# Attention sandwich on eight cores: first-norm apply on one engine, later zeroing, fewer fillers, a halved last store, new orders

## What was changed

LN1's apply runs on DVE for all four parts. Pool's first zeroing of `QS` waits until two tiles have been normalised. The three fillers ahead of the first K/V projection go. The last unit's finishing step and its store are each cut in two halves of 128 columns, the second store on ACT's queue. All the order tables and the bank string are new; the entries shown are those of the start and of the tail.

```diff
 PE_AT = {
...
-    "transpose_x": dict(enumerate([-1000, -999, -997, -996], 0)),
-    "project_kv": dict(enumerate([-1000, -998, -995, 301], 0)),
-    "project_q": dict(enumerate([-1000, -998, -996, -993], 0)),
-    "turn_v": dict(enumerate([-999, 101, 300, 700], 0)),
+    "transpose_x": dict(enumerate([-1000, -999, -998, -997], 0)),
+    "project_kv": dict(enumerate([-1000, -998, -997, -993], 0)),
+    "project_q": dict(enumerate([-1000, -998, -995, -994], 0)),
+    "turn_v": dict(enumerate([-999, -996, 200, 901], 0)),
...
-    "out_project": dict(enumerate([1000, 2200, 3400, 7900, 7903, 7904, 7906, 7906], 0)),
-    "turn_x2": dict(enumerate([1500, 2900, 4600, 7905, 7906, 7906, 7907, 7908], 0)),
-    "ffn": dict(enumerate([1900, 3100, 7300, 7906, 7906, 7907, 7908, 7908], 0)),
+    "out_project": dict(enumerate([1100, 2100, 3400, 6100, 7900, 7902, 7903, 7905], 0)),
+    "turn_x2": dict(enumerate([1700, 3000, 5000, 7901, 7903, 7905, 7906, 7907], 0)),
+    "ffn": dict(enumerate([2900, 6700, 7904, 7905, 7906, 7906, 7907, 7907], 0)),
 }
 DVE_AT = {
     "ln1_stats": dict(enumerate([-1000, -999, -999, -998], 0)),
     "ln1_var": dict(enumerate([-1000, -999, -999, -996], 0)),
-    "ln1_apply": dict(enumerate([-1000, -997], 0)),
+    "ln1_apply": dict(enumerate([-1000, -997, -996, -995], 0)),
     "low_k": dict(enumerate([-998], 0)),
-    "low_q": dict(enumerate([-995], 0)),
+    "low_q": dict(enumerate([-996], 0)),
     "sum_wf": dict(enumerate([-996], 0)),
     "wo_rows": dict(enumerate([-994], 0)),
     "wf_rows": dict(enumerate([-995], 0)),
...
 POOL_AT = {
-    "ln1_rstd": dict(enumerate([-1000, -999, -999, -998], 0)),
-    "neg_mean": dict(enumerate([-999, -996, 301, 700], 0)),
-    "ln1_apply": dict(enumerate([-999, -998], 2)),
-    "low_k": dict(enumerate([-998, 100, 300], 1)),
-    "low_q": dict(enumerate([-998, 301, 701], 1)),
-    "ones_k": dict(enumerate([-995], 1)),
-    "zero_q": dict(enumerate([-1000, -998, -997, -996], 0)),
-    "split_max": dict(enumerate([-998, -995, 400, 1000, 1502, 1900, 2101, 2300], 0)),
+    "ln1_rstd": dict(enumerate([-1000, -999, -999, -999], 0)),
+    "neg_mean": dict(enumerate([-998, -998, 700, 701], 0)),
+    "ln1_apply": {},
+    "low_k": dict(enumerate([-998, -996, 700], 1)),
+    "low_q": dict(enumerate([-997, 300, 701], 1)),
+    "ones_k": dict(enumerate([-999], 1)),
+    "zero_q": dict(enumerate([-1000, -999, -998, -998], 0)),
+    "split_max": dict(enumerate([-997, 0, 700, 1100, 1500, 1901, 2100, 2201], 0)),
...
 SP_AT = {
-    "stack_high_k": dict(enumerate([0, 4, 5, 8], 0)),
-    "stack_low_k": dict(enumerate([0, 3, 7, 9], 0)),
-    "stack_high_q": dict(enumerate([0, 2, 6, 8], 0)),
-    "stack_low_q": dict(enumerate([0, 2, 8, 10], 0)),
-    "stack2_high_q": dict(enumerate([1], 0)),
+    "stack_high_k": dict(enumerate([0, 2, 4, 9], 0)),
+    "stack_low_k": dict(enumerate([1, 3, 7, 7], 0)),
+    "stack_high_q": dict(enumerate([0, 4, 5, 6], 0)),
+    "stack_low_q": dict(enumerate([1, 4, 5, 8], 0)),
+    "stack2_high_q": dict(enumerate([2], 0)),
     "stack2_low_q": dict(enumerate([0], 0)),
-    "stack_m": dict(enumerate([4, 5, 9, 10, 10, 10, 10, 10], 0)),
-    "store_out": dict(enumerate([10, 10, 10, 10, 10, 10, 10, 10], 0)),
+    "stack_m": dict(enumerate([4, 4, 7, 9, 9, 9, 9, 10], 0)),
+    "store_out": dict(enumerate([9, 10, 10, 10, 10, 10, 10, 10], 0)),
 }
...
-KEEP_AT = {'transpose_x': {0: 12}, 'project_kv': {0: 3}}
+KEEP_AT = {'transpose_x': {0: 12}}
...
+            def store_half():
+
+                sp.wait_ge(half_out_ready, 1)
+                b, qt = UNIT_AT[UNITS - 1]
+                sp.dma_start(out_v[:, b, qt, 0:P], outb[:, UNITS - 1, 0:P]).then_inc(out_stored, 16)
...
                 for u in at(SP_AT, "store_out", place):
-                    store_out(u)
-            sp.wait_ge(out_stored, 16 * UNITS)
+                    if u < UNITS - 1:
+                        store_out(u)
+                    else:
+                        store_half()
+            sp.wait_ge(out_stored, 16 * (UNITS + 1))
...
+            b, qt = UNIT_AT[UNITS - 1]
+            act.wait_ge(last_out_ready, UNITS - min(DVE_AT["finish_last"]))
+            act.dma_start(out_v[:, b, qt, P:D], outb[:, UNITS - 1, P:D]).then_inc(out_stored, 16)
...
             def finish_last(u):
                 dve.wait_ge(ln4.rstd_done, u + 1)
-                nc.vector.scalar_tensor_tensor(outb[:, u, :], bank("ffn", u)[:, 0:D], ln4.rstd[:, u:u + 1],
-                                               tsum[:, u, :], ALU.mult, ALU.add).then_inc(last_out_ready, 1)
+                if u < UNITS - 1:
+                    nc.vector.scalar_tensor_tensor(outb[:, u, :], bank("ffn", u)[:, 0:D], ln4.rstd[:, u:u + 1],
+                                                   tsum[:, u, :], ALU.mult, ALU.add).then_inc(last_out_ready, 1)
+                else:
+                    for ready, c in ((half_out_ready, 0), (last_out_ready, 1)):
+                        nc.vector.scalar_tensor_tensor(outb[:, u, P * c:P * (c + 1)], bank("ffn", u)[:, P * c:P * (c + 1)],
+                                                       ln4.rstd[:, u:u + 1], tsum[:, u, P * c:P * (c + 1)], ALU.mult,
+                                                       ALU.add).then_inc(ready, 1)
...
             def zero_q(i):
 
+                if i == 0:
+
+                    pool.wait_ge(xhat_dve, 2)
                 nc.gpsimd.memset(QS[:, 1, ZERO_HEADS * i:ZERO_HEADS * (i + 1)].bitcast(F32), 0.0).then_inc(q_zeroed[1], 1)
```

More of the change, by code:

```diff
@@ L18 @@
 PE_AT = {
-    "max_tile": dict(enumerate([-997, -997, -997, -997, -996, -996, -996, -996, -993, -993, -993, -993, -992, -992, 100, 103,
[5 rows of a table removed]
-    "turn_m": dict(enumerate([-994, 102, 1001, 2201, 3401, 5001, 6101, 6701], 0)),
-    "pv": dict(enumerate([302, 1100, 1100, 2300, 2300, 2600, 3700, 3700, 4100, 4300, 5000, 5500, 5700, 6100, 6700, 6700,
-        7300, 7900, 7900, 7903], 0)),
-    "transpose_x": dict(enumerate([-1000, -999, -997, -996], 0)),
-    "project_kv": dict(enumerate([-1000, -998, -995, 301], 0)),
@@ L30 @@
-    "project_q": dict(enumerate([-1000, -998, -996, -993], 0)),
-    "turn_v": dict(enumerate([-999, 101, 300, 700], 0)),
-    "wf_means": dict(enumerate([100], 0)),
-    "turn_o": dict(enumerate([600, 1500, 2901, 4600, 7300, 7301, 7902, 7904], 0)),
-    "turn_o_normed": dict(enumerate([700, 1900, 3101, 5001, 7901, 7901, 7904, 7905], 0)),
-    "out_project": dict(enumerate([1000, 2200, 3400, 7900, 7903, 7904, 7906, 7906], 0)),
-    "turn_x2": dict(enumerate([1500, 2900, 4600, 7905, 7906, 7906, 7907, 7908], 0)),
@@ L37 @@
-    "ffn": dict(enumerate([1900, 3100, 7300, 7906, 7906, 7907, 7908, 7908], 0)),
+    "max_tile": dict(enumerate([-996, -996, -996, -996, -994, -994, -994, -994, -994, -994, -992, 100, 200, 201, 300, 300,
[5 rows of a table added]
+    "turn_m": dict(enumerate([-994, 300, 1101, 2301, 3700, 5002, 6101, 6701], 0)),
+    "pv": dict(enumerate([301, 1102, 1102, 2300, 2302, 2302, 3700, 3900, 4200, 4500, 5002, 5400, 5700, 6101, 7300, 7300,
+        7300, 7900, 7900, 7902], 0)),
+    "transpose_x": dict(enumerate([-1000, -999, -998, -997], 0)),
@@ new lines @@
+    "project_kv": dict(enumerate([-1000, -998, -997, -993], 0)),
+    "project_q": dict(enumerate([-1000, -998, -995, -994], 0)),
+    "turn_v": dict(enumerate([-999, -996, 200, 901], 0)),
+    "wf_means": dict(enumerate([300], 0)),
+    "turn_o": dict(enumerate([600, 1400, 2900, 5001, 6700, 7900, 7901, 7903], 0)),
+    "turn_o_normed": dict(enumerate([900, 1701, 3001, 5002, 7300, 7901, 7902, 7904], 0)),
+    "out_project": dict(enumerate([1100, 2100, 3400, 6100, 7900, 7902, 7903, 7905], 0)),
+    "turn_x2": dict(enumerate([1700, 3000, 5000, 7901, 7903, 7905, 7906, 7907], 0)),
@@ L54 @@
-    "scale_f": dict(enumerate([2300, 3300], 0)),
+    "copy_mT": dict(enumerate([-992, 301, 1100, 2300, 3500, 5000, 6101, 6600], 0)),
+    "copy_xT": dict(enumerate([-1000, -998, -997, -995], 0)),
+    "high_k": dict(enumerate([-999, -996, -994, 300], 0)),
+    "high_q": dict(enumerate([-999, -995, -993, -991], 0)),
+    "keep_v": dict(enumerate([-1000, -997, -993, -991], 0)),
+    "keep_q": dict(enumerate([-994, -993, -992], 1)),
+    "take_v": dict(enumerate([-998, -993, 301, 1101], 0)),
+    "copy_o": dict(enumerate([301, 1102, 2301, 4500, 6101, 7300, 7800, 7902], 0)),
@@ new lines @@
+    "copy_oT": dict(enumerate([800, 1700, 3001, 5100, 7300, 7901, 7902], 0)),
+    "ln2_squares": dict(enumerate([1100, 2100, 3700, 6100, 7900, 7903, 7904], 0)),
+    "ln2_scale": dict(enumerate([1101, 2300, 3900], 0)),
+    "ln3_squares": dict(enumerate([2200, 4200, 6100, 7902, 7903, 7905, 7905, 7907], 0)),
+    "copy_x2T": dict(enumerate([1600, 3000, 5000, 7903, 7904, 7905, 7906], 0)),
+    "ln4_squares": dict(enumerate([2900, 7900, 7904, 7905, 7906, 7906, 7907], 0)),
+    "scale_f": dict(enumerate([3001, 7902], 0)),
@@ L64 @@
     "wf_rows": dict(enumerate([-995], 0)),
[L65 to L72, removed]
+    "wf_columns": dict(enumerate([2900], 0)),
```

(42 more changed lines are left out.)

## The program it belongs to

```python
def block(x, Wq, Wk, Wv, Wo, weight, disha):
    x = x + layernorm(attn(layernorm(x), Wq, Wk, Wv, Wo))
    x = x + layernorm(ffn(layernorm(x), weight, disha))
    return x

def attn(x, Wq, Wk, Wv, Wo):          # causal, H = 16, KVH = 4, DH = 16
    q, k, v = heads(x @ Wq.T), heads(x @ Wk.T), heads(x @ Wv.T)
    k, v = repeat(k, 4), repeat(v, 4)
    scores = q @ k.T * DH ** -0.5 + causal
    return merge(softmax(scores) @ v) @ Wo.T

def ffn(x, weight, disha):            # disha: 64 x 256
    pooled = x.reshape(..., 4, 64).sum(axis=-2)
    return x @ weight.T + pooled @ disha
```

## Where the time went without the edit

| what | value |
|---|---|
| time, median of 3 runs | 105.6 us (105.58 to 105.79) |
| time of the profiled execution | 105.84 us |
| its span, slowest core (all cores) | 104.1 us (103.5 to 104.1) |
| PE (TensorE matmul) busy | 95.2 us, 91% |
| DVE (VectorE) busy | 78.3 us, 75% |
| ACT (ScalarE) busy | 77.2 us, 74% |
| POOL (GpSimd) busy | 63.7 us, 61% |
| chain that ended last | PE 62%, POOL 12%, DMA 7%, ACT 6% |

### Profiler output for the unedited kernel

How to read it: one execution, slowest core, us unless ns; L and a number is a source line. 1 busy time by engine, 2 the same in 40 slices (tenths; PEclk the granted TensorE clock), 3 DMA queues, 4 the chain that set the end, 5 groups by cost and what they waited for, 6 DMA issues and landing times.

```text
span 104.1 us, 2227 instructions; the slowest of 8 cores (103.5 to 104.1 us)
## 1 busy us (share of the span) xinstructions
PE 95.2 (91%) x598; PEld 56.0 (54%) x598; DVE 78.3 (75%) x328; ACT 77.2 (74%) x186; POOL 63.7 (61%) x133
## 2 busy tenths in 40 slices
PE   4979797997999999999999999999999999999910
PEld 1336586875754645664366442754453646688800
DVE  3376998999799999999998668987982220458471
ACT  3933535344777877999799899999998999678810
POOL 7853999995579279615783226510651849268870
PEclk9999999999999999999999999999999999999999
DMA  1997356532235810200000000000000110000132
GB/s 51 276 213 216 105 172 204 158 111 72 50 137 153 303 31 3 101 6 6 0 0 0 0 13 0 3 0 6 6 9 0 57 50 0 0 6 6 70 126 101
DMA packets 8219, 7.34 MB, mean 71 GB/s; under 512 B 784, under 2 KB 7952, under 8 KB 8208
## 3 DMA queue, kind: packets, MB, share of 16 engines
q1 hardware_dynamic: 7920, 6.95, 22.5%
q10 hardware_dynamic: 288, 0.26, 0.7%
HBM read 2.10 MB, written 1.05 MB: 30 GB/s over the span
## 4 chain that ended last, share of the span: by engine, by line
PE 62%; POOL 12%; DMA 7%; ACT 6%; issue 4%; SPq 4%; DVE 1%; POOLq 1%; ACTq 0%
PE ps_bank L632 18%; PE ps_bank L616 12%; PE ps_bank L598 10%; PE ps_bank L659 7%; DMA x_sb<-x 6%; POOL xhat L1052 5%; PE ps_bank L677 4%; PE ps_bank L641 4%; POOL ln_rstd L1030 3%; ACT PT L772 3%; ACT ln_squares L791 3%; DMA KS<-k_split 2%; PE ps_bank L649 2%; SPq L364 2%; PE ps_bank L607 1%
## 5 line engine op out<-in xcount | busy, mean ns | idle before, releaser
L902 DVE CUSTOM_DVE_ANT_0 masked_scores<-ps_bank,causal 128x128 bf16<-128x128 f32 (+3 forms) x128 | 54.1, 487 | 5.0 <-PE ps_bank L598 4.5
L772 ACT ACTIVATE PT<-ps_bank 128x512 f32<-128x512 f32 x80 | 42.2, 605 | 2.0 <-PE ps_bank L616 1.3
L1099 POOL TENSOR_SCALAR_AFFINE_SELECT PT<-PT 128x512 f32<-128x512 f32 x32 | 19.6, 635 | 12.9 <-ACT PT L772 12.8
L598 PE MATMUL ps_bank<-KS,QS 64*128 64x128 f32 (+3 forms) x128 | 22.4, 353 | 1.1 <-DMA KS<-k_split 0.5
L616 PE MATMUL ps_bank<-QS,KS 64*128 64x512 f32 x80 | 20.8, 434 | 0.0
L632 PE MATMUL ps_bank<-PT,V 128*32 128x512 f32 x160 | 20.3, 601 | 0.1
L598 PEld LDWEIGHTS ps_bank<-KS,QS 64*128 64x128 f32 x128 | 13.3, 185 | 8.8 <-DVE m_raw L902 3.3
L616 PEld LDWEIGHTS ps_bank<-QS,KS 64*128 64x128 f32 x80 | 10.5, 184 | 5.9 <-DVE m_raw L902 1.9
L1030 POOL TENSOR_TENSOR ln_rstd<-ln_veps,powexp 128x1 f32<-128x1 f32 (+1 forms) x20 | 11.7, 586 | 1.7 <-POOL ln_veps L1036 0.2
L902 DVE DVE_READ_ACCUMULATOR2_ANT m_raw<- 128x1 f32 x128 | 10.7, 83 | 0.0
L911 DVE RECIPROCAL rz<-ps_bank 128x16 f32<-128x16 f32 x8 | 2.0, 256 | 9.5 <-PE ps_bank L641 9.5
(11 more groups left out here) (84 smaller groups left out, 130.2 us busy)
## 6 DMA issues: line engine op xcount, KB each, us to landing
QS<-q_split SPq DMA_DIRECT2D x9, 256.0 KB, 2.6
block_out<-xhat SPq DMA_DIRECT2D x8, 128.0 KB, 1.9
x_sb<-x SPq DMA_DIRECT2D x7, 128.0 KB, 5.7
KS<-k_split SPq DMA_DIRECT2D x12, 64.0 KB, 2.1
QS<-q_split SPq DMA_DIRECT2D x6, 128.0 KB, 2.2
wout_sb<-wout SPq DMA_DIRECT2D x1, 512.0 KB, 6.2
wqkv_sb<-wqkv SPq DMA_DIRECT2D x1, 256.0 KB, 3.7
x_sb<-x ACTq DMA_DIRECT2D x1, 128.0 KB, 2.8
```

Source lines behind the costliest of these rows:

```text
L598: last = nc.tensor.matmul(bank("max", n)[:, w * i:w * (i + 1)], QS[row:row + TILE, b, s, P * qt:P * (qt + 1)], KS[row:row + TILE, b, s % T ...
L772: nc.scalar.activation(PT[:, s % RING, :], bank("s", s)[:], ACT.Exp).then_inc(exp_done, 1)
L902: nc.vector.tensor_tensor_reduce(out=masked_scores[:, done % 3, 0:w], in0=bank("max", n)[:, w * i:w * (i + 1)], in1=causal[:, S - w:S], sc ...
L1099: nc.gpsimd.affine_select(out=v, in_=v, compare_op=ALU.is_ge, fill=0.0, base=0, pattern=[[0, HG], [1, P]], channel_multiplier=-1).then_inc ...
```

## On the chip

Run time went up by 3.6%.

The changed kernel is slower: 109.83 us median against 105.69 us beside it on the same chip, a ratio of 1.0355 with a 95% interval of 1.0292 to 1.0418. Medians are over all executions, while the ratios leave out slow ones, here one of 115.85 us of the kernel before and the one of 110.54 us of the changed kernel, so the two medians don't divide to the ratio. In it six cores have a mean clock of TensorE under 0.98; in the other three, of 108.89 to 110.36 us, it is five to seven cores.

The account below looks back on a forecast made before the run. TensorE was taken to bound the kernel from about 26 to 97 us. Gap gain 1.0 to 1.5, start 0 to 0.3, last store 0 to 0.1, less 0.3 for VectorE: 1.0 us off 105.6, thus 104.6 us, between 103.6 and 105.8.

Parts of the forecast that it names:

- Pool's load leaves the chain, and the projections move into TensorE's early gaps: Before about 26 us: with Pool free, later projections run in TensorE's early gaps, winning 1.0 to 1.5 us.
- VectorE pays 0.72 us a pair of applies and starts its maxima about 1 us later: At the start: normalising a pair takes VectorE 0.72 us, Pool 3.09; maxima about 1 us later, perhaps 0.3 us lost.
- VectorE's slack after 57 us takes the delay back: VectorE, nearly full up to 57 us, has slack in later slices; perhaps 0.3 us was counted for its later start.
- The strongest way to the other side: First half and middle: VectorE's later start reaches every exponential, new orders add a wait; 106.3 us, slower at 0.18.
- Fillers and the first pair: Before the first K/V projection: 0.82 us of fillers and 0.61 us of first-pair excess go; 0 to 0.3 us won.
- The halved last store: At the end: the last finishing step, 0.48 us, becomes two halves with two stores; 0 to 0.1 us won.

## Review

### Why the prediction was wrong

The prediction was 104.6 us, faster by 1 us; the kernel took 109.83 us beside 105.69, slower by 3.55% (2.9 to 4.2). By the middles of its terms the sum was 1.15 us rather than 1.0, which changes nothing here. The main cause: on the slowest cores VectorE's first maximum starts at 19.63 us instead of 16.76 (core by core 1.6 to 2.8 us later), because Pool's memsets, moved to 12.8 to 17.6 us, stretch VectorE's last applies and its weight centring by 2.3 us; TensorE then waits for maxima in 20 to 24 us, and on six of eight cores its clock falls to half for 3 to 7 us. With the same applies and the other new orders, but with K's ones preset at 6.4 to 7.0 us and the last three zeroings of Q behind the low half of the third part's K, so that no memset meets this work, the first maximum starts on average 0.3 us later than before and the kernel took 106.52 us, 0.9% (0.4 to 1.4) above the kernel before.

- **Pool's load leaves the chain, and the projections move into TensorE's early gaps: right.** Pool's two pairs of applies (3.09 us for the first) are gone, the second part's low K is made at 15.14 us instead of 18.57, and TensorE is busy 8.0 of the 8 us from 12 to 20 us, where it was 6.9. With the memsets out of VectorE's way, core 0 was busy 13.59 of the 14 us from 12 to 26 us against 12.85 before, and its first score started at 24.66 us against 25.66.
- **VectorE pays 0.72 us a pair of applies and starts its maxima about 1 us later, which takes perhaps 0.3 us off the gain: this is the step that failed.** 0.72 us is the price beside an idle Pool. The prediction had the other price before it, 1.33 us for the pair under a memset, and counted only that this one collision goes. It did not ask where the memsets of a freed Pool would land. They landed on the fourth pair (1.70 us) and on the centring of the FFN weight's rows (1.97 us for 0.61). Instead of 1 us the delay was 1.6 to 2.8 us; without these collisions it was 0.3 us. What it cost was some 2 us even on the cores whose clock did not fall.
- **VectorE's slack after 57 us takes the delay back: wrong.** The delay bites long before, at 20 to 24 us, where TensorE waits for VectorE's maxima. Cores that kept their clock span 105.6 and 106.1 us, some 2 us more than the 103.5 to 104.1 us of before; with the memsets out of the way, seven cores are back at 103.9 to 104.8 us.
- **The clock was missing from the sum.** The page before showed it at full in every slice, and nothing was set aside for its fall. The slowest core, at 0.50 from 22.4 to 29.3 us, spans 108.7 us, 2.6 to 3.1 us more than the two cores that kept it. With two filler matmuls ahead of each of six maximum tiles in this stretch the clock stayed at full on all cores though VectorE was as late, so the fall hangs on how little TensorE has to do there; the fillers cost more than they saved (110.96 us). The Trainium skill, "TensorE: Matmul & The Clock Gate", section "What's actually happening", says that the array's default is the throttled clock and that activity releases it. The trace agrees in this: 0.50 on six of eight cores without the fillers, 1.00 on all eight with them.
- **The strongest way to the other side was named, a later VectorE and a new wait, but priced at 106.3 us.** That is 0.7 us over the kernel before. The delay alone cost some 2 us, and nothing was in it for the clock.
- **Fillers and the first pair: nearly nothing, as said.** With the three fillers ahead of the first K/V projection put back the kernel took 109.60 us, no difference that can be measured. The first pair of applies did fall from 1.33 to 0.73 us.
- **The halved last store: 0 to 0.1 us was said.** From the start of the last finishing step to the end of the span it is 2.6 us (106.12 to 108.7) against 2.8 us before (101.31 to 104.1); no run measured it by itself.
- **Why there was no gain even with the memsets out of the way.** The chain of core 0 then ends on another engine. From 91 us on it runs over Pool's small steps of the tail's norms:

```profile
99.60 0.28 POOL ln_veps L1084
...
99.95 0.54 POOL ln_rstd L1054
...
101.16 0.35 DVE xhat L956
```

Core 0 of the kernel before reaches its last finishing step at 101.11 us, by a chain that is TensorE's up to 97.2 us. So the microsecond that the first score gained was given back by the end. Which of the new orders in the tail does it was not tried.

That the applies on VectorE alone are enough, in the orders of the kernel before, is shown by that kernel with this one part: 110.26 us. There the Wo centring met Pool's low half of Q and a memset, 2.31 us for 0.62, TensorE waited 2.74 us, and all eight cores lost the clock. Moving that centring behind the twelfth maximum tile put the first maximum back to 17.08 us, but opened a wait of 1.78 us at 28 us, with the clock falling on five cores, and the kernel took 109.98 us. In the changed kernel, too, it was not enough to free VectorE: with the ones and three zeroings put behind the second part's low Q the first maximum started at 17.48 us, but SyncE, which sends in order, waited 1.4 us for the late ones, TensorE waited 0.9 to 1.9 us for the first unit's maxima, the clock fell on four cores, and the kernel took 109.68 us.

### What to carry to other kernels

When work leaves an engine, look at what that engine will do in the time set free, and beside which instructions of others it will then run: take the duration of an SBUF operation from a row with the other engine at work, not from a quiet one. Where a kernel passes from one stage to the next with TensorE just fed, a delay of 1 to 3 us must be priced with the clock, whose fall cost this kernel about as much again as the delay; on eight cores one core that falls is enough. Filler matmuls in this stretch kept the clock here but lengthened TensorE's path, from 109.83 to 110.96 us.

### What the runs showed of the hardware

- A Pool memset and a `TENSOR_SCALAR` of VectorE from SBUF to SBUF hold each other up: single applies of 128x256 took 0.37 to 1.38 us in the changed kernel and single `wfrow` steps 0.34 and 1.71 us, while the maxima, which read PSUM, took the same 0.29 us (128x128) and 0.42 us (128x256) with a memset beside them and without, in the changed kernel with the memsets put behind the second part's low Q. The Trainium skill, "SBUF — State Buffer", section "SBUF: two separate sides", says that GpSimd and an instruction of VectorE in a two-port mode share a pair of ports, which the one that starts first holds for its whole instruction while the other is fully blocked. The trace agrees: the excess of a pair, 1.0 to 1.4 us, is about the 0.95 us of one memset or somewhat more. Pool pays too: the small `ln_veps` step, 0.22 us elsewhere, took 1.22 us beside a pair of applies and the addition of `wfsum` behind it, in the kernel before with the applies on VectorE.
- Short waits of TensorE can be enough for half clock, and their length does not decide it. In the changed kernel all eight cores waited 1.2 to 1.5 us in sum in the hand-over, 0.6 us at most at a time; six fell, and the two that kept the clock had waited longest. In the kernel before with the applies on VectorE and Wo's centring late, all eight cores waited 1.8 us at a stroke and five fell. What tells the cores apart no run shows; the slowest sets the time. This is seen in the spread too: the four times of the changed kernel lie 108.89 to 110.54 us.
- The fall can come while TensorE still waits or up to some microseconds later, when it is busy again. In the changed kernel it came on core 4 at 22.4 us, behind three of its waits and ahead of one of 0.15 us, and on core 0 at 24.3 us, when they were over; in the changed kernel with the ones put early and three zeroings late, core 7 fell at 27.9 us, 2.2 us behind the wait ahead of its first score.
- At 0.50 eight projection matmuls took 3.41 us instead of 1.89.
